# A linear-attention, MoE and selective-scan block on one core: four states of each half summed by TensorE alone, small operands of the attention stage in PSUM

## The chip, the cores and the metric

The program runs on one core of a Trainium2 chip. The metric is the device time of one execution, in microseconds. Three runs of the kernel before took 2339.89, 2334.15 and 2333.06 us (median 2334.15). TensorE is called PE, VectorE DVE, ScalarE ACT, GpSimd POOL and SyncE, which issues most transfers, SP.

## The reference

Input is `x` of 8 sequences x 1024 positions x 128 channels, fp32. Four residual blocks follow each other, each closed by a layer norm:

```
x = LN(x + linear_attention(x))          # 16 heads, relu features with decay
x = LN(x + attention_and_experts(x))     # softmax attention over the 8 sequences, router, 16 experts
x = LN(x + selective_scan(x))            # 2 x 128 inner channels, 16 states
x = LN(x + mlp(x))                       # two gated inputs, two hidden layers of 512, one output
```

The second block has a causal softmax over keys `k <= s` (8 sequences, so up to 8 keys per query), a router (`softmax(ln2 @ W_router)`, the two largest of 16), the place of each token in its expert's buffer (a running count, cut at the capacity), a scatter into the buffers and the experts' MLP. The third block's core is

```
deltaA = exp(delta[..., None] * A);  deltaB_x = delta[..., None] * B[:, :, None, :] * x[..., None]
h = deltaA * h + deltaB_x            # along the 1024 positions, for each channel and each of 16 states
y = einsum('bn,bdn->bd', C, h)       # sum over the 16 states of C_n * h_n
```

## The kernel before, in words

Five stretches follow each other: linear attention (0 to 154 us), the attention stage (154 to 528), the experts (528 to 703), a prologue of the scan stage (to 795), and the scan stage with its tail (795 to 2340).

**Attention stage.** Its work is cut into named steps, `STEP.s` or `STEP.s.k` with sequence `s` and key `k`, and each engine runs them in an order written out by hand (`TENSOR_C`, `SCALAR_C`, `VECTOR_C`, `GPSIMD_C`; `PAIRS` gives the three pairs of PSUM banks to PE's results in turn). A score of a query with a key is a multiply and a reduction per head. Either POOL multiplies (`Q.s.k`, L485, from SBUF copies that ACT made with `QE.s`) and DVE reduces (`S.s.k`, L589), or DVE does both with the query still in PSUM (`D.s.k`, L609 and L589). DVE then does the softmax (`SM` largest score, `SB` subtraction L629, `SS` sums), the layer norms (`X`, `AT`, `HA`, `XF`), the router (`LM`, and `RA` with L667 and L671) and the places (`RB`). POOL multiplies attention weights with values (`V.s.k`, L492), takes the roots of the norms (`R`, L471 and three small instructions) and scatters each token tile into the experts' buffers (`SC.s.t`, L502, two per tile, 128 in all). `SC.s` needs `RB.s`; the experts need all scatters. PE's `RT.s` writes the router's logits.

**Scan stage.** Eight bodies, one for a sequence; bodies 2 to 5 are one loop. A body has 32 units `u` = 16 states x 2 halves of the channels. For each unit ACT makes `dA` (exp, L1192), DVE the product `dBx` into PSUM (L1343) and the scan into `h[u % 4]` (L1355), and POOL multiplies `h` by the row C of the state, in place (L1580). For every odd unit POOL adds the unit before to it (L1586), and PE adds this pair sum into the accumulator bank with two matmuls by the identity (L1640, the piece `+u`; the trace has four records for the two). SP loads the rows B and C of each unit, broadcast over the partitions, into three buffers each, strictly in order: `load_c` (L1127) waits until buffer `u % 3` is free. Between the units each engine does pieces of two other things, by lists `TENSOR`, `SCALAR`, `VECTOR`, `GPSIMD`, `SYNC`: the preparation of the next sequence (gathers `g0` to `g7` of the experts' rows on POOL, `turn`, `u..`, `z..`, `bc`, `dt` on PE) and the MLP of the sequence before (`w1`, `w2`, `h1`, `h2`, `w3`, for halves `a` and `b`, L1711, L1720, L1728). Their results take two PSUM banks in turn.

The buffer of a C row is free again when POOL has multiplied with it. `h[0]` and `h[2]` are free when POOL's pair sum is done (`s_evenfree`), `h[1]` and `h[3]` when PE has added them (`s_oddfree`):

```
if u % 2 == 0:   product.then_inc(s_Cfree[u % RB], 1)
else:            # the pair sum, then s_Cfree, and s_evenfree and s_ch after it
mm.then_inc(s_acc if n == NS - 1 else s_oddfree, 1)          # PE, after the matmuls of the pair
```

## Time and profile before

| | |
|---|---|
| three runs | 2333.06 to 2339.89 us, median 2334.15 |
| the profiled execution | 2342.34 us, of which 2340.5 are the span |
| attention stage | 154 to 528 us |
| scan bodies 0, 1, 2, ... start at | 795, 977, 1162.5, 1338.6, 1526.5, 1702.7, 1889, 2065, end 2223 |
| busy in the span | PE 1751.4, DVE 1526.8, POOL 1511.5, ACT 1158.2 us |

All times below are from the one profiled execution, counted from the start of its span. A line of grouped instructions gives the engine, the operation with its operands, the count, then busy time in total and the mean of one in ns, then the idle time of the engine just before them with what ended most of it. A releaser such as "DVEq L1352" is the semaphore wait at that line in the engine's own sequencer; L1352 is DVE's wait for an odd `h` (or for the accumulator at the first of them), L1350 its wait for an even `h`. PEclk is the granted clock of PE as a part of full speed.

### The profile page before, as it was taken

Reading aid. Unit: us, or ns where it says so; the run is one execution under the profiler, and the core shown is the slowest. Engines: PE = TensorE matmul, PEld = TensorE weight load, DVE = VectorE, ACT = ScalarE, POOL = GpSimd, SP = SyncE. Lnnn points to the kernel's source line nnn. Section 1 sums busy time; section 2 is a strip of 40 time slices with the busy share of each in tenths; the row PEclk is TensorE's granted clock in tenths of the full one; section 3 lists DMA queues with packets and bytes.
Section 4 is the critical chain, followed back from the end, with each engine's and each line's share of the span. In section 5 each row is a group of like instructions: output and inputs, shape, how many; then the busy total and the mean of one; then the engine's idle time right before and its main releaser. Section 6 shows DMA issues by size and latency. Waiting matters only on the chain. (4 is left out here: it accounts for less than half of the span.)

```text
span 2340.5 us, 26290 instructions
## 1 busy us (share of the span) xinstructions
PE 1751.4 (75%) x6264; PEld 963.2 (41%) x6264; DVE 1526.8 (65%) x1984; ACT 1158.2 (49%) x1467; POOL 1511.5 (65%) x978
## 2 busy tenths in 40 slices
...
GB/s 70 200 1 10 44 29 32 53 38 173 158 177 49 91 202 212 239 168 225 190 203 221 194 205 215 170 219 214 186 188 224 182 215 188 205 214 233 181 14 9
DMA packets 119088, 353.42 MB, mean 151 GB/s; under 512 B 17057, under 2 KB 33881, under 8 KB 118688
## 3 DMA queue, kind: packets, MB, share of 16 engines
...
## 5 line engine op out<-in xcount | busy, mean ns | idle before, releaser
L1580 POOL TENSOR_TENSOR m_h<-m_h,m_Cs 128x1024 f32<-128x1024 f32 x256 | 606.1, 2373 | 184.4 <-POOLq L1579 163.3
L1355 DVE TENSOR_TENSOR_SCAN m_h<-m_dA,ps 128x1024 f32<-128x1024 f32 x256 | 585.2, 2286 | 101.8 <-DVEq L1352 81.0
L1640 PE MATMUL ps<-m_h,const 128*128 128x512 f32 x512 | 270.3, 659 | 101.7 <-PEq L1638 101.7
L1343 DVE TENSOR_TENSOR ps<-m_Bs,ps 128x1024 f32<-128x1024 f32 x256 | 313.6, 1225 | 47.3 <-DVEq L1339 40.1
L1192 ACT ACTIVATE m_dA<-m_delta,m_rate 128x1024 f32<-128x1024 f32 x256 | 282.0, 1141 | 57.0 <-ACTq L1189 53.5
L1586 POOL TENSOR_TENSOR m_h<-m_h 128x1024 f32<-128x1024 f32 x128 | 302.6, 2364 | 10.0
L1537 POOL DMA_INDIRECT m_got<-slot_outs,m_slots x128 | 123.9, 968 | 230.4 <-POOLq L1535 189.8
L1720 PE MATMUL ps<-m_hb,wmf 128*128 128x512 f32 x448 | 224.5, 654 | 44.9 <-PEq L1627 40.8
L1720 PE MATMUL ps<-m_ha,wmf 128*128 128x512 f32 x448 | 199.3, 595 | 12.3 <-PEq L1627 9.4
L1640 PEld LDWEIGHTS ps<-m_h,const 128*128 128x128 f32 x512 | 103.9, 210 | 251.0 <-issue 250.9
L1203 ACT ACT_TABLE_LOAD x96 | 123.2, 1283 | 159.6 <-ACTq L1202 158.7
L1720 PEld LDWEIGHTS ps<-m_hb,wmf 128*128 128x128 f32 x448 | 91.9, 210 | 169.3 <-issue 169.3
L502 POOL DMA_INDIRECT slot_rows<-Z,to_row x128 | 127.2, 994 | 52.1 <-issue 38.1
L858 DVE COPY e_ye<-ps 128x640 f32<-128x640 f32 x32 | 26.4, 824 | 185.0 <-DVEq L857 185.0
L1711 PE MATMUL ps<-m_fT,wmf 128*128 128x512 f32 x224 | 116.2, 629 | 29.6 <-PEq L1627 19.7
L1720 PEld LDWEIGHTS ps<-m_ha,wmf 128*128 128x128 f32 x448 | 83.9, 190 | 125.5 <-issue 125.5
L1665 PE MATMUL ps<-m_xT,wmf 128*128 128x512 f32 x256 | 124.7, 639 | 13.5 <-PEq L1627 12.7
L1203 ACT ACTIVATE m_ha<-ps,wmf 128x512 f32<-128x512 f32 x112 | 75.6, 687 | 101.5 <-ACTq L1202 101.0
L1192 ACT ACT_TABLE_LOAD x85 | 109.1, 1283 | 6.5 <-ACTq L1191 3.5
L1398 DVE SCALAR_TENSOR_TENSOR m_x_st<-m_got,wmf,m_x_st 128x128 f32<-128x128 f32 x128 | 83.7, 722 | 32.5 <-DVEq L1395 31.4
L758 PE MATMUL ps<-b_av,const 128*128 128x512 f32 x144 | 78.0, 692 | 17.9 <-POOL b_av L492 13.9
L719 PE MATMUL ps<-wa,b_zT 128*128 128x128 f32 (+1 forms) x512 | 71.3, 298 | 24.5 <-ACTq L523 11.9
...
## 6 DMA issues: line engine op xcount, KB each, us to landing
m_Bs<-bc_rows SPq DMA_DIRECT2D x256, 512.0 KB, 4.9
m_Cs<-bc_rows SPq DMA_DIRECT2D x256, 512.0 KB, 4.1
slot_rows<-a_zeros SPq DMA_DIRECT2D x20, 512.0 KB, 7.5
...
a_x<-x_dram SPq DMA_DIRECT2D x8, 512.0 KB, 4.8
x_res<-X SPq DMA_DIRECT2D x8, 512.0 KB, 2.7
...
```

The source lines that it names most:

```text
L502: nc.gpsimd.indirect_dma_start(slot_rows, bass.IndirectOffsetOnAxis(ap=to_row[:, t, c:c + 1], axis=0), Z2[:, t % (ZS * GT), :], None, boun ...
L1192: nc.scalar.activation(dA[u % RA][:], delta[p][:, u // NS, :], ACT.Exp, scale=rate[:, u:u + 1]).then_inc(s_dA, 1)
L1203: nc.scalar.activation(dst, src, func, **kw).then_inc(done, 1)
L1343: product = nc.vector.tensor_tensor(dBx, Bs[u % RB][:], dxp, ALU.mult)
L1355: nc.vector.tensor_tensor_scan(h[u % 4][:], dA[u % RA][:], dBx, 0.0, ALU.mult, ALU.add)._wait_ge(v_product, 1).then_inc(v_scan, 1)
L1537: nc.gpsimd.indirect_dma_start(got[:, t, k, :], None, slot_outs, bass.IndirectOffsetOnAxis(ap=slots[:, t, k:k + 1], axis=0)).then_inc(q_go ...
L1580: product = nc.gpsimd.tensor_tensor(h[u % 4][:], h[u % 4][:], Cs[u % RB][:], ALU.mult)
L1586: nc.gpsimd.tensor_tensor(h[u % 4][:], h[u % 4][:], h[u % 4 - 1][:], ALU.add)._wait_ge(g_product, 1).then_inc(g_sum, 1)
L1640: mm = nc.tensor.matmul(acc[:, col[c]], ident, h[u % 4][:, col[c]], start=False, stop=n == NS - 1)
L1665: mm = nc.tensor.matmul(to, w_conv[:, j, o * P:(o + 1) * P], xT[:, j + c * BANK:j + (c + 1) * BANK], start=j == 0, stop=j == TAPS - 1)
L1711: nc.tensor.matmul(take(job), f[piece[0:2]][:, k * P:(k + 1) * P], fT[:], start=True, stop=True).then_inc(j_act if piece[1] == "1" else j_ ...
L1720: mm = nc.tensor.matmul(to, f[layer][:, k * HID + o * P:k * HID + (o + 1) * P], src[:, k, :], start=k == 0, stop=k == MB - 1)
```

## The change

Two parts of the program change.

1. Attention stage. The largest score `smax`, the sum `lsum`, the two probabilities `pk` and the places `placed` lie in PSUM instead of SBUF or of another PSUM bank (`pk` and `lsum` now in one bank with `logits`, `placed` and `numbers`; `smax` in the other with `largest` and `hot`). Since `logits` shares a bank with what `RA` and `RB` use, PE's `RT.s` waits for `RB` of the sequence before instead of for `LM`. New orders: POOL makes 9 of the 36 score products instead of 15, DVE 27 instead of 21, ACT makes 5 query copies instead of 7, and the first scatter stands after `V.3.3` instead of after `V.2.2`.
2. Scan stage. States 6, 7, 14 and 15 of each half are `DIRECT`: POOL makes no pair sum for (6, 7) and (14, 15), and PE adds each of the four by itself. There are 32 pair sums fewer in the program, and 8 more matmuls in a body (16 records). For these units the C buffer is given free by PE, after its wait for the product, instead of by POOL. Each `h` buffer has a semaphore of its own. The lists of all engines are new; ACT's switches between function tables 33 times a body instead of 29.

On PE, at the same place of the loop's body (between `z..` and the first gated pieces): `L1640` is an addition into the accumulator, `L1705` T0, `L1711` w1 or w2, `L1686` bc, `L1678` dt, `L1665` and `L1670` u and z. Before:

```order
L1640 MATMUL ps1<-m_h1,const 128x512 x2
L1670 MATMUL ps1<-m_xT,wmf 128x512 x3
L1640 MATMUL ps1<-m_h3,const 128x512 x2
L1665 MATMUL ps1<-m_xT,wmf 128x512 x4
L1686 MATMUL ps1<-m_uu1,wmf 32x512 x2
L1705 MATMUL ps1<-const,m_xf 128x128 x4
L1678 MATMUL ps1<-m_uu1,wmf 128x512 x2
L1711 MATMUL ps1<-m_fT,wmf 128x512
L1640 MATMUL ps1<-m_h1,const 128x512 x2
L1640 MATMUL ps1<-m_h3,const 128x512 x2
L1711 MATMUL ps1<-m_fT,wmf 128x512 x3
```

After, where the same lines are ten lines further on (`L1650`, `L1715`, `L1721`, `L1696`):

```order
L1650 MATMUL ps1<-m_h3,const 128x512 x2
L1650 MATMUL ps1<-m_h1,const 128x512 x2
L1715 MATMUL ps1<-const,m_xf 128x128 x4
L1650 MATMUL ps1<-m_h2,const 128x512 x2
L1721 MATMUL ps1<-m_fT,wmf 128x512 x2
L1696 MATMUL ps1<-m_uu1,wmf 32x512 x2
L1721 MATMUL ps1<-m_fT,wmf 128x512 x2
L1650 MATMUL ps1<-m_h3,const 128x512 x2
L1696 MATMUL ps1<-m_uu1,wmf 32x512 x2
```

The additions +3 and +5 stand ahead of T0, and +6 (of `m_h2` alone) and +7 stand apart, with w1.0a, w1.1a, bc0, w1.2a and w2.0a between them.

On POOL, units 5 to 9 of the loop's body: `L1580` is the product with C (`L1584` after), `L1586` the pair sum (`L1592` after), `L1537` the gathers (`L1541` after). Before:

```order
L1580 TENSOR_TENSOR m_h1<-m_h1,m_Cs2 128x1024
L1586 TENSOR_TENSOR m_h1<-m_h1,m_h0 128x1024
L1580 TENSOR_TENSOR m_h2<-m_h2,m_Cs0 128x1024
L1580 TENSOR_TENSOR m_h3<-m_h3,m_Cs1 128x1024
L1586 TENSOR_TENSOR m_h3<-m_h3,m_h2 128x1024
L1580 TENSOR_TENSOR m_h0<-m_h0,m_Cs2 128x1024
L1537 DMA m_got<-slot_outs,m_slots 128x128 x2
L1580 TENSOR_TENSOR m_h1<-m_h1,m_Cs0 128x1024
L1586 TENSOR_TENSOR m_h1<-m_h1,m_h0 128x1024
```

After:

```order
L1584 TENSOR_TENSOR m_h1<-m_h1,m_Cs2 128x1024
L1592 TENSOR_TENSOR m_h1<-m_h1,m_h0 128x1024
L1541 DMA m_got<-slot_outs,m_slots 128x128 x2
L1584 TENSOR_TENSOR m_h2<-m_h2,m_Cs0 128x1024
L1584 TENSOR_TENSOR m_h3<-m_h3,m_Cs1 128x1024
L1541 DMA m_got<-slot_outs,m_slots 128x128 x2
L1584 TENSOR_TENSOR m_h0<-m_h0,m_Cs2 128x1024
L1541 DMA m_got<-slot_outs,m_slots 128x128 x2
L1584 TENSOR_TENSOR m_h1<-m_h1,m_Cs0 128x1024
L1592 TENSOR_TENSOR m_h1<-m_h1,m_h0 128x1024
```

The sum of `m_h3` and `m_h2` is gone, and gathers that stood together behind unit 9 stand singly between the units.

On POOL in the attention stage, around the first scatter (`L502`, `L505` after): `L492` (`L495`) is a product with values, `L485` (`L488`) a score product, `L469` to `L472` (`L472` to `L475`) a root. Before:

```order
L492 TENSOR_TENSOR b_av0<-b_attn0,b_V0 128x1024
L492 TENSOR_TENSOR b_av1<-b_attn0,b_V0 128x1024
L492 TENSOR_TENSOR b_av2<-b_attn0,b_V0 128x1024
L502 DMA slot_rows<-Z2,to_row 20480x128 x2
L485 TENSOR_TENSOR b_qk1<-b_Q1,wmf 128x1024
L485 TENSOR_TENSOR b_qk2<-b_Q1,wmf 128x1024
L469 TENSOR_SCALAR b_nm1<-b_mv1 128x8
L470 TENSOR_SCALAR b_ve1<-b_mv1 128x8
L471 TENSOR_TENSOR b_rs1<-b_ve1,minus_half 128x8
L472 TENSOR_TENSOR b_nm1<-b_nm1,b_rs1 128x8
L485 TENSOR_TENSOR b_qk0<-b_Q1,wmf 128x1024
L502 DMA slot_rows<-Z2,to_row 20480x128 x8
```

After:

```order
L495 TENSOR_TENSOR b_av0<-b_attn1,b_V0 128x1024
L495 TENSOR_TENSOR b_av1<-b_attn1,b_V0 128x1024
L495 TENSOR_TENSOR b_av2<-b_attn1,b_V0 128x1024
L472 TENSOR_SCALAR b_nm0<-b_mv0 128x8
L473 TENSOR_SCALAR b_ve0<-b_mv0 128x8
L474 TENSOR_TENSOR b_rs0<-b_ve0,minus_half 128x8
L475 TENSOR_TENSOR b_nm0<-b_nm0,b_rs0 128x8
L488 TENSOR_TENSOR b_qk2<-b_Q0,wmf 128x1024
L495 TENSOR_TENSOR b_av0<-b_attn1,b_V0 128x1024
L505 DMA slot_rows<-Z2,to_row 20480x128 x6
```

The four value products of sequence 3 now stand ahead of the first scatter, and fewer score products lie between the scatters.

The diff, with its tables cut:

```diff
-            lg, lmax, lsum, first_of = pb("lg", [P, GT, EXP]), pb("lmax", [P, GT]), pb("lsum", [P, GT]), pb("first_of", [P, GT])
+            lg, lmax, first_of = pb("lg", [P, GT, EXP]), pb("lmax", [P, GT]), pb("first_of", [P, GT])
...
-            logits, shares_bank = PS[1][:, 2 * BANK:2 * BANK + P], PS[1][:, 3 * BANK:4 * BANK]
-            placed, hot = shares_bank[:, 0:P], shares_bank[:, P:3 * P].rearrange("p (k t e) -> p k t e", k=2, e=EXP)
-            largest, numbers = placed.rearrange("p (t e) -> p t e", e=EXP), shares_bank[:, 3 * P:3 * P + EXP]
+            small, shares_bank = PS[1][:, 2 * BANK:3 * BANK], PS[1][:, 3 * BANK:4 * BANK]
+            logits, placed, pk = small[:, 0:P], small[:, P:2 * P], small[:, 2 * P:3 * P].rearrange("p (k t) -> p k t", k=2)
+            numbers, lsum = small[:, 3 * P:3 * P + EXP], small[:, 3 * P + EXP:3 * P + EXP + GT]
+            largest, smax = shares_bank[:, 0:P].rearrange("p (t e) -> p t e", e=EXP), shares_bank[:, 3 * P:4 * P]
+            hot = shares_bank[:, P:3 * P].rearrange("p (k t e) -> p k t e", k=2, e=EXP)
...
-                                pe.wait_ge(c_LM, s)
+                                pe.wait_ge(c_RB, s)
...
+            DIRECT = frozenset([6, 7, 14, 15])
...
-            TENSOR = ("w3.1 +29- +31- turn0 turn1 u00 u01 out0 out1 u10 z00 +1 z01 z10 z11 +3 u11 bc0 T0 dt00 w1.0a +5 +7 "
...
-                      "h2.0a +15 h2.1a h2.2a +17 h2.3a w3.0 w1.0b w1.1b +19 w1.2b w2.0b w1.3b w2.1b w2.2b +21 w2.3b h1.0b "
...
+            TENSOR = ("turn0 +29- +30- +31- w3.1 turn1 u00 u01 u10 out0 out1 z00 z01 +1 u11 z10 dt00 z11 +3 +5 T0 +6 w1.0a "
+                      "w1.1a bc0 w1.2a w2.0a +7 bc1 w1.3a w2.1a dt01 +9 w2.2a w2.3a dt10 dt11 h1.0a h1.1a T1 +11 h1.2a "
+                      "h1.3a +13 +14 h2.0a +15 h2.1a +17 h2.2a h2.3a w3.0 w1.0b +19 w1.1b w1.2b w2.0b w1.3b w2.1b w2.2b "
+                      "w2.3b +21 +22 h1.0b +23 h1.1b h1.2b h1.3b +25 h2.0b h2.1b h2.2b +27 h2.3b").split()
...
-                        if u % 2 == 0:
-                            v.wait_ge(s_evenfree, 1).then_inc(s_evenfree, -1)
-                        elif u % NS != 3:
-                            v.wait_ge(s_oddfree, 1).then_inc(s_oddfree, -1)
+                        if u % NS != 3:
+                            v.wait_ge(s_hfree[u % 4], 1).then_inc(s_hfree[u % 4], -1)
...
-                            g.sem_inc(s_evenfree, 1)
+                            g.sem_inc(s_hfree[summing[0] % 4 - 1], 1)
...
-                            if u % 2 == 0:
+                            if u % NS in DIRECT:
+                                product.then_inc(s_cd, 1)
+                            elif u % 2 == 0:
                                 product.then_inc(s_Cfree[u % RB], 1)
...
-                        pe.wait_ge(s_ch, 1).then_inc(s_ch, -1)
+                        if n in DIRECT:
+                            pe.wait_ge(s_cd, 1).then_inc(s_cd, -1)
+                            pe.sem_inc(s_Cfree[u % RB], 1)
+                        else:
+                            pe.wait_ge(s_ch, 1).then_inc(s_ch, -1)
                         for c in range(2):
                             mm = nc.tensor.matmul(acc[:, col[c]], ident, h[u % 4][:, col[c]], start=False, stop=n == NS - 1)
-                        mm.then_inc(s_acc if n == NS - 1 else s_oddfree, 1)
+                        mm.then_inc(s_acc if n == NS - 1 else s_hfree[u % 4], 1)
```

## Rows read from the trace of the kernel before

**Rows 1.** Stretches: length, busy PE, PEld, DVE, ACT, POOL, then PEclk, DMA share, GB/s.
```profile
154.00:528.00 374.00, 203.54 (x1008) 149.45 (x1008) 253.58 (x572) 107.23 (x191) 270.44 (x243) 0.76 0.08 32
795.00:977.00 182.00, 88.80 (x140) 31.50 (x140) 146.37 (x133) 89.44 (x100) 152.75 (x80) 0.64 0.56 185
1162.50:1889.00 726.50, 609.62 (x1621) 276.77 (x1620) 578.91 (x577) 475.53 (x556) 606.27 (x345) 0.96 0.62 203
```

**Rows 2.** Lines of POOL, attention stage; columns: busy, mean ns, idle before.
```profile
L502 POOL DMA_INDIRECT slot_rows<-Z,to_row x128 | 127.2, 994 | 52.1 <-issue 38.1 <-DVEq L696 13.9
L492 POOL TENSOR_TENSOR b_av<-b_attn,b_V 128x1024 f32<-128x1024 f32 x36 | 70.6, 1986 | 9.2 <-ACT b_attn L566 6.9 <-PE ps L758 2.1
L485 POOL TENSOR_TENSOR b_qk<-b_Q,wmf 128x1024 f32<-128x1024 f32 x15 | 35.0, 2360 | 2.5 <-ACTq L523 2.5
L471 POOL TENSOR_TENSOR b_rs<-b_ve,minus_half 128x8 f32<-128x8 f32 x16 | 26.8, 1673 | 2.9 <-POOLq L462 2.9
```

**Rows 3.** Timeline of POOL: first and last scatter of the attention stage.
```profile
233.94 1.24 POOL L502 DMA_INDIRECT slot_rows<-Z,to_row  x1 [9.37 <-DVEq L696]
...
522.25 0.97 POOL L502 DMA_INDIRECT slot_rows<-Z,to_row  x1 [0.30 <-issue]
```

**Rows 4.** Lines of DVE, attention stage.
```profile
L609 DVE TENSOR_TENSOR b_qd<-ps,wmf 128x1024 f32<-128x1024 f32 x21 | 25.6, 1219 | 7.5 <-DVEq L575 3.8 <-ACTq L523 3.7
...
L589 DVE TENSOR_REDUCE b_score<-b_qk 128x128 f32<-128x1024 f32 x15 | 17.5, 1213 | 2.9 <-POOL b_qk L485 2.1 <-DVEq L575 0.8
...
L629 DVE TENSOR_TENSOR b_attn<-b_score,b_smax 128x128 f32<-128x128 f32 (+7 forms) x8 | 16.7, 2085 | 1.9 <-DVEq L575 1.6
...
L671 DVE TENSOR_TENSOR ps<-b_lg,b_pk 128x128 f32<-128x128 f32 x16 | 12.9, 804 | 2.4
...
L667 DVE TENSOR_TENSOR b_lg<-b_lg,b_lsum 128x128 f32<-128x128 f32 x8 | 7.1, 889 | 1.2
...
L672 DVE SCALAR_TENSOR_TENSOR ps<-ps,const 128x128 f32<-128x128 f32 x16 | 4.8, 299 | 2.4
```

**Rows 5.** Timeline of DVE: one L629 of 1024 elements, attention stage.
```profile
406.91 1.23 DVE L629 TENSOR_TENSOR b_attn<-b_score,b_smax 128x1024 f32<-128x1024 f32 x1 [0.34 <-DVEq L575]
```

**Rows 6.** Lines of scan bodies 2 to 5, 1162.5 to 1889.
```profile
L1580 POOL TENSOR_TENSOR m_h<-m_h,m_Cs 128x1024 f32<-128x1024 f32 x128 | 302.5, 2370 | 51.9 <-POOLq L1579 46.4 <-POOLq L1558 2.4 <-POOLq L1534 2.1
...
L1355 DVE TENSOR_TENSOR_SCAN m_h<-m_dA,ps 128x1024 f32<-128x1024 f32 x128 | 292.6, 2286 | 50.1 <-DVEq L1352 36.3 <-DVEq L1350 9.8
...
L1586 POOL TENSOR_TENSOR m_h<-m_h 128x1024 f32<-128x1024 f32 x65 | 154.6, 2378 | 5.1
...
L1640 PE MATMUL ps<-m_h,const 128*128 128x512 f32 x256 | 122.8, 607 | 11.8 <-PEq L1638 11.8
...
L1203 ACT ACT_TABLE_LOAD x56 | 71.8, 1283 | 82.5 <-ACTq L1202 82.0
```

**Rows 7.** Waits of scan bodies 2 to 5: total, times, longest.
```profile
DVE m_h L1355 <- DVEq L1352: 36.3, 14, 7.1
...
DVE m_h L1355 <- DVEq L1350: 9.8, 3, 3.6
```

**Rows 8.** Timeline of DVE, body 3: the scan of unit 9.
```profile
1396.64 2.29 DVE L1355 TENSOR_TENSOR_SCAN m_h<-m_dA,ps 128x1024 f32<-128x1024 f32 x1 [7.11 <-DVEq L1352]
```

**Rows 9.** Timeline of PE, body 3: four places where it had waited or not.
```profile
1393.68 1.10 PE L1711 MATMUL ps<-m_fT,wmf 128*128 128x512 f32 x2 [1.66 <-PEq L1627]
...
1479.79 6.73 PE L1720 MATMUL ps<-m_hb,wmf 128*128 128x512 f32 x8 [4.12 <-PEq L1627]
...
1496.65 3.60 PE L1720 MATMUL ps<-m_hb,wmf 128*128 128x512 f32 x8
...
1521.77 3.81 PE L1728 MATMUL ps<-wmf,m_hb 128*128 128x128 f32 x32 [2.92 <-PEq L1627]
```

**Rows 10.** The granted clock around the row of 6.73 us.
```profile
1479.00:1486.00 7.00, 6.21 (x8) 2.63 (x9) 6.38 (x4) 0.14 (x1) 5.36 (x3) 0.51 0.76 243
```

**Rows 11.** DMA issues of the C rows in the scan stage.
```profile
m_Cs<-bc_rows SPq DMA_DIRECT2D x256, 512.0 KB, 4.1
```

More of the change, by code:

```diff
@@ L624, in _ @@
                         elif what == "SM":
-                            own(nc.vector.tensor_reduce(smax[:], over_keys(score, s), AX, ALU.max))
+                            own(nc.vector.tensor_reduce(smax, over_keys(score, s), AX, ALU.max))
                         elif what == "SB":
@@ L664, in _ @@
                             v.wait_ge(c_LE, s + 1)
-                            own(nc.vector.tensor_reduce(lsum[:], lg[:], AX, ALU.add))
-                            own(nc.vector.reciprocal(lsum[:], lsum[:]))
+                            own(nc.vector.tensor_reduce(lsum, lg[:], AX, ALU.add))
+                            own(nc.vector.reciprocal(lsum, lsum))
                             own(nc.vector.tensor_tensor(lg[:], lg[:], per_tile(lsum), ALU.mult))
@@ L698, in _ @@
                     own(nc.vector.tensor_scalar(keep, rowf[:], PAST, None, ALU.is_lt))
-                    own(nc.vector.tensor_tensor(gates.rearrange("p t k -> p k t"), pk[:], keep, ALU.mult))
+                    own(nc.vector.tensor_tensor(gates.rearrange("p t k -> p k t"), pk, keep, ALU.mult))
                     own(nc.vector.tensor_tensor(rowf[:], rowf[:], keep, ALU.mult))
@@ L1007, in program @@
             AHEAD = frozenset("g0 g1 g2 g3 g4 g5 g6 g7 mix xroot xnorm".split())
-            TENSOR_0 = ("+1 turn0 turn1 u00 u01 +3 u10 z00 z01 z10 z11 +5 u11 bc0 +7 dt00 dt01 bc1 dt10 dt11 +9 +11 +13 +15 "
-                        "+17 +19 +21 +23 +25 +27").split()
+            TENSOR_0 = ("+1 turn0 turn1 u00 u01 +3 u10 z00 z01 z10 z11 +5 u11 bc0 +6 +7 dt00 dt01 bc1 dt10 dt11 +9 +11 +13 "
+                        "+14 +15 +17 +19 +21 +22 +23 +25 +27").split()
             SCALAR_0 = ("A4 A5 A6 A7 A8 xnorm turn0 turn1 u00 A9 u01 A10 u10 z00 z01 z10 z11 A11 u11 A12 bc0 A13 dt00 dt01 "
@@ L1028, in program @@
+            SCALAR = ("A4 turn0 turn1 A5 u00 ynorm1 u01 A6 A7 A8 A9 A10 u10 z00 z01 u11 z10 norm0 A11 A12 dt00 z11 T0 w1.0a "
[3 rows of a table added]
+                      "h2.3b").split()
+            VECTOR = {0: ["w3.1", "ystats1"], 1: ["G1"], 3: ["out0"], 4: ["out1", "stats"], 9: ["w2.0a"], 10: ["w2.1a"],
+                      11: ["w2.2a", "w2.3a"], 17: ["G0"], 21: ["w3.0", "ystats0"], 22: ["w2.0b"], 23: ["w2.1b"],
                       24: ["w2.2b", "w2.3b"], 25: ["mix"]}
-            GPSIMD = {2: ["yroot1"], 3: ["g0"], 4: ["g1", "g2"], 5: ["g3", "root"], 9: ["g4"], 10: ["g5", "g6", "g7"],
-                      15: ["soft00", "soft10"], 17: ["soft01"], 20: ["soft02"], 21: ["soft11"], 23: ["yroot0"],
-                      26: ["soft12", "xroot"]}
```

49 lines of the change are left out of this document (23 added, 26 removed), and 46 rows, old and new, of tables (GPSIMD_C, SCALAR, SCALAR_C, TENSOR_C).

## The prediction

> **What bounds the kernel now.** I read the busy time by stretch first. In the attention stage (154 to 528) POOL is busy 270 of 374 us, DVE 254; in scan bodies 2 to 5 no engine is full: of 726.5 us PE is busy 609.6, POOL 606.3, DVE 578.9, so 117, 120 and 148 us stand idle, about 29, 30 and 37 per body [rows 1]. A cut on one engine there pays only where another engine waits for it. So I went to the lines and the waits.
>
> In the attention stage the grouped lines of POOL [rows 2] and its timeline [rows 3] show what sets the end: 128 scatters, the first at 233.9, the last over at 523.2. A scatter is 0.97 us with 0.30 of idle time behind it for its issue, so 1.27, 163 us for all. Between first and last lie 289.3 us, which these scatters, 30 value products (1.99), 11 score products (2.36) and 9 roots (1.67, with three small instructions and gaps some 2.8, an estimate) fill to 163.2 + 59.6 + 26.0 + 25.2 = 274.0, so 15.3 us are idle. POOL is the bound from the first scatter on; DVE sets when this first one may start: it waited 9.37 us for DVE.
>
> In the scan stage DVE's scan (2.29 us) waits at two places for a free `h`: 36.3 us at the wait for odd buffers, which PE frees (or, at the first of a half, for the accumulator), 9.8 us at the wait for even ones, which POOL frees: 9.1 and 2.5 us per body [rows 7]. The longest, 7.11 us, is the scan of unit 9 [rows 8]; it waits for PE's addition +5, which on PE stands behind a w1 piece that itself had waited 1.66 [rows 9].
>
> **The attention stage.** The grouped lines of DVE [rows 4] show small multiplications with both inputs in SBUF that take far longer than their size: L671 takes 0.804 on average, while L672 of the same size with an operand in PSUM takes 0.299; L667 0.889; L629, over 36 keys, 16.7 us, where one of 8 keys took 1.23 when undisturbed [rows 5], 0.154 a key, so 5.5. The excess is 16 x 0.505 = 8.1, 8 x 0.59 = 4.7 and 11.2, together 24 us. All three now have one input in PSUM, so I take the 24 off DVE (bounds: nothing, to all of it). Six more D steps add a multiply each, 6 x 1.22 = 7.3. DVE nets -17; POOL loses six score products, 6 x 2.36 = -14.2.
>
> The Trainium skill ("SBUF — State Buffer", Who interferes with whom) says that a DVE instruction with two SBUF inputs and a GpSimd instruction that reads SBUF exclude each other, and that the later one is blocked, whichever it is. The rows of L671 beside L672 agree for DVE. By the rule POOL also gets back the turns it lost; the sum by the rule would be lower by what POOL lost, and the value products' mean gives no sign of more than a microsecond.
>
> On POOL's own path it is less simple. The four products V.3 are now ahead of the first scatter, and of the score products only 3 remain behind it; behind the first scatter stand 26 value products, 3 score products, 7 roots and the scatters: 51.6 + 7.1 + 19.6 + 163.2 = 241.5, with the same 15.3 idle 256.8 us. But the first scatter needs RB.0, and DVE now does more ahead of it: three more D steps (2.43 each, multiply and reduction), two more reductions of 1.21, so 9.7, and one more sequence's norms, softmax and maxima. A sequence's DVE work without scores and excess is (253.6 - 21 x 2.43 - 15 x 1.21 - 24)/8 = 20.0, of which I take three fifths, 12, as its part ahead of LM, RA and RB (an estimate). First scatter 233.9 + 9.7 + 12 = 255.6, end 512.4 instead of 523.2: **-11**. Bounds: -26 if the idle time goes too, +5 if it doubles. DVE finishes its last places far ahead of the last scatter; it does not take over.
>
> RT.s now waits for RB of the sequence before, seven times a trip by way of PE, and behind RT on PE stand the next sequences' projections. No such wait is in the trace; PE's waits for another engine shown here run from 1.66 to 4.12 [rows 9], so 12 to 29 us on DVE, which idles 120 in this stage. I take nothing at the end, as the scatters behind are queued; at most it makes the doubled idle time above.
>
> **The scan stage.** POOL loses four sums a body, 4 x 2.378 = 9.5 us [rows 6]. PE gets 16 records. Eight at full clock run 3.60, so 16 take 7.2. Where they stand: +22 in front of the first h1 piece that PE had waited 4.12 for, +6 and +7 around the place of 1.66, +30 in front of the last layer, which had waited 2.92 [rows 9]. These gaps hold 8.7, so nearly all is hidden; I charge 0.5 per body (bounds 0 and 7.2). ACT gets four more table switches of 1.28, 5.1 us in a body where it is idle 63 [rows 1, 6]: hidden.
>
> The row of 6.73 us ran at a granted clock of 0.51, which is the 1.2 GHz level [rows 10]; the same eight records at full clock take 3.60 [rows 9]. "TensorE: Matmul & The Clock Gate" of the Trainium skill (What's actually happening) says that activity releases a throttle that is there by default. The row agrees; by the rule filling that gap would give back all of the 3.1, by the row alone I cannot tell. I take half, 1.5.
>
> Gains per body: unit 9's wait for +5 (now ahead of T0 and the first w1), about half of the 9.1, say 4.4; the wait for POOL 2.5; half the slow piece 1.5. Paid: w3.1 (3.81) now stands behind turn0 and three additions, and DVE gets its result some 3.3 later; PE's additions 0.5; C loads 1 (a guess between 0 and rival D). Net a gain of 3.6; the ends are a gain of 9.5, all that POOL loses, and a loss of 7.2, all that PE gets. Over bodies 1 to 6: 21.6. Body 0 has no MLP; POOL is busy 152.8 of 182.0, PE 88.8 [rows 1], so I take half of the 9.5 there, 5; body 7 about 1. Scan: **-27**.
>
> Sum: -11 - 27 = -38, of the profiled 2342.3 (span 2340.5 and 1.8 around it) 2304. That execution stands 8.2 above the median of the runs, so 2334.2 - 38 = **2296**.
>
> **Rivals.** A: POOL paces the scan stage. For: it is one of the two busiest there, and products and sums alone are 457 of its 606 us [rows 6]. Then all of 9.5 comes back: 8 x 9.5 + 11 = 87, 2247. Against: its products waited 46.4 us for `h` [rows 6], so it often waits for DVE.
>
> B: The scan stage gives nothing, as the bodies are set by the chain of MLP and preparation pieces over all engines; what goes from POOL turns into idle time. For: three engines idle 29 to 37 a body. Then -6 to -11: 2323 to 2328.
>
> C: PE paces. It is the busiest in bodies 2 to 5 (84%) [rows 1]. Then the 7.2 of each body lies open: 8 x 7.2 = 58, less 11: 2381.
>
> D, slower by one mechanism: the C buffer of a direct unit is freed by PE, where POOL freed it. SP loads in strict order, so the load for units 9, 10, 17, 18, 25, 26 and the next body's 0 and 1 and every load behind it stand until PE comes by. A buffer is wanted again three units on, at DVE's closest spacing of 2.29 + 1.22 [rows 4, 6] 3 x 3.51 = 10.5 us, less the product's own 2.37 and the landing 4.1 [rows 11]: PE may be 4.0 late. From there it decides. Between +6 and +7 stand three w1 pieces, a bc piece and a w2: 12 records at 0.45, 5.4, and with one wait as that of 1.66 7.1 us. If the two of a pair are late by 2.5 to 4 together beyond the slack at each of four places (an estimate), 10 to 16 per body come up, 80 to 128; with -38 left of the rest 2376 to 2424. Against: additions that end a body stand together, and near unit 9 DVE waited, so its spacing is wider.
>
> **Numbers.** Main 0.45 (own range 2278 to 2322), A 0.17, B 0.18, C 0.10, D 0.10. No change that a measurement can tell is 0.3%, 7 us: 2327 to 2341. Faster is main, A and about half of B: 0.70; the same 0.10; slower C and D: 0.20. The range takes half of A and the near edge of C and D: 2250 to 2350.
>
> **What would show it.** L671, L667 and L629 at 0.3, 0.3 and near 0.15 a key; first scatter near 256 and last near 512; the pair sums 96 instead of 128 and the bodies 3 to 4 us shorter, body 0 five; the scan of unit 9 without its 7 us; the first h1 piece at 3.6. Wrong it is if the scan's waits name B or C rows that were not there (D), if PE has no idle time in front of h1 and the bodies are longer (C), or if POOL idles 9 more per body at the same length (B).

## The result

The changed kernel takes 2324.88 us (median of 5 runs, 2319.85 to 2326.89), the kernel before 2333.46 (5 runs): ratio 0.9944, 95% interval [0.9929, 0.9959]. It is faster, by 8.6 us between the medians and 13 by the ratio, where 38 were forecast. The profiled execution has a span of 2325.1 us. Both profiled executions are slower than the medians, that of before by 8.9 us and that of after by 2.0, so differences of a few microseconds between two profiles say little.

The stretches that answer to [rows 1]; the columns are length, then busy time of PE, its weight loads, DVE, ACT and POOL:

```profile
154.00:515.00 361.00, 210.03 (x1008) 158.46 (x1008) 244.74 (x578) 106.35 (x190) 254.00 (x237) 0.74 0.09 33
786.00:966.00 180.00, 93.93 (x158) 35.48 (x159) 146.83 (x131) 90.73 (x102) 145.70 (x77) 0.71 0.56 187
1145.20:1878.90 733.70, 632.81 (x1699) 291.21 (x1699) 565.86 (x576) 499.75 (x572) 566.69 (x328) 0.96 0.59 202
```

The scan stage begins at 786 instead of 795. From there the time runs as before: bodies 2 to 5 take 733.7 us where they took 726.5, body 0, forecast 5 us shorter, takes 180 where it took 182, and from the first scan of body 0 to the last of body 7 it is 1422.3 us in this profile and 1423.2 in that of before. POOL is busy 39.6 us less in the four bodies, PE 23.2 more.

The attention stage did what was forecast. Its first and last scatter, beside [rows 3]:

```profile
256.64 1.24 POOL L505 DMA_INDIRECT slot_rows<-Z,to_row  x1 [1.15 <-DVEq L699]
...
510.22 0.97 POOL L505 DMA_INDIRECT slot_rows<-Z,to_row  x1 [0.30 <-issue]
```

Forecast were 255.6 for the first and 512.4 for the end; the end is 511.2. The three small operations on DVE lost their excess (L632, L674 and L670 are L629, L671 and L667 of [rows 4]), but two others, which still have everything in SBUF, gained some:

```profile
L685 DVE TENSOR_TENSOR_SCAN b_earlier<-b_run_on,b_marked 128x144 f32<-128x144 f32 x8 | 9.6, 1201 | 1.2
L632 DVE TENSOR_TENSOR b_attn<-b_score,ps 128x128 f32<-128x128 f32 (+7 forms) x8 | 6.0, 755 | 2.1 <-DVEq L578 2.0
L674 DVE TENSOR_TENSOR ps<-b_lg,ps 128x128 f32<-128x128 f32 x16 | 4.7, 296 | 2.3
L698 DVE CAST to_row<-b_rowf 128x16 uint32<-128x16 f32 x8 | 4.0, 502 | 1.2
L670 DVE TENSOR_TENSOR b_lg<-b_lg,ps 128x128 f32<-128x128 f32 x8 | 2.3, 286 | 1.2
```

In the kernel before, these two others read:

```profile
L682 DVE TENSOR_TENSOR_SCAN b_earlier<-b_run_on,b_marked 128x144 f32<-128x144 f32 x8 | 5.3, 666 | 1.2
L695 DVE CAST to_row<-b_rowf 128x16 uint32<-128x16 f32 x8 | 1.4, 178 | 1.2
```

So 23.7 us left the three lines (16.7 + 12.9 + 7.1 to 6.0 + 4.7 + 2.3), and 6.9 came up in the other two. In the trace of the change the four L685 that take 0.95 us or more and the three L698 that take 0.45 or more all run while POOL does a product. The longest:

```profile
377.15 2.84 DVE L685 TENSOR_TENSOR_SCAN b_earlier<-b_run_on,b_marked 128x144 f32<-128x144 f32 x1
```

The scan stage, lines of bodies 2 to 5, beside [rows 6] and [rows 7] (busy and mean ns, then idle before); L1584 is POOL's product, L1359 the scan, L1592 the pair sum, L1650 PE's additions, L1413 the w2 pieces on DVE:

```profile
L1584 POOL TENSOR_TENSOR m_h<-m_h,m_Cs 128x1024 f32<-128x1024 f32 x128 | 302.6, 2372 | 78.8 <-POOLq L1583 58.9 <-POOLq L1528 14.8 <-POOLq L1581 2.1
L1359 DVE TENSOR_TENSOR_SCAN m_h<-m_dA,ps 128x1024 f32<-128x1024 f32 x128 | 292.7, 2286 | 36.7 <-DVEq L1356 32.8
L1592 POOL TENSOR_TENSOR m_h<-m_h 128x1024 f32<-128x1024 f32 x48 | 113.0, 2354 | 3.8
L1650 PE MATMUL ps<-m_h,const 128*128 128x512 f32 x320 | 156.6, 619 | 18.7 <-PEq L1645 9.8 <-PEq L1648 8.9
L1413 DVE SCALAR_TENSOR_TENSOR m_hb<-ps,wmf,m_ha 128x512 f32<-128x512 f32 x32 | 23.7, 750 | 53.9 <-DVEq L1412 53.5
```

The pair sums are fewer, and POOL's products stand idle 78.8 us instead of 51.9. In all POOL is idle 167 us of these four bodies, where it was 120: the relief is idle time. The wait of the scans went from 50.1 to 36.7. The wait of w2 is what grew. Two rows of before and two of after, from the views of waits (total, times, longest); L1697 and L1707 are the out pieces on PE:

```profile
DVE m_hb L1409 <- DVEq L1408: 24.1, 28, 3.4
...
PE ps L1697 <- PEq L1617: 10.1, 4, 2.5
```
```profile
DVE m_hb L1413 <- DVEq L1412: 53.5, 24, 7.9
...
PE ps L1707 <- PEq L1623: 23.8, 4, 9.6
```

The scan of unit 9 in body 3, which had waited 7.11 us [rows 8], starts at once, and the next instruction of DVE waits longer than that for w2.0a:

```profile
1376.16 2.29 DVE L1359 TENSOR_TENSOR_SCAN m_h<-m_dA,ps 128x1024 f32<-128x1024 f32 x1
1386.37 0.75 DVE L1413 SCALAR_TENSOR_TENSOR m_hb<-ps,wmf,m_ha 128x512 f32<-128x512 f32 x1 [7.92 <-DVEq L1412]
```

### The profile page after: what moved, and what is told of

Its sections match the earlier page's. It is cut to its first block and busy times, and to the rows that moved or that the text cites. A ratio compares the mean times of both kernels' runs of the same rounds, so it can differ in the third digit from the quotient of the medians.

```text
span 2325.1 us, 26474 instructions
## 1 busy us (share of the span) xinstructions
PE 1789.6 (77%) x6392; PEld 994.5 (43%) x6392; DVE 1501.9 (65%) x1990; ACT 1202.9 (52%) x1498; POOL 1417.1 (61%) x940
## 5 line engine op out<-in xcount | busy, mean ns | idle before, releaser
L1584 POOL TENSOR_TENSOR m_h<-m_h,m_Cs 128x1024 f32<-128x1024 f32 x256 | 606.4, 2375 | 227.7 <-POOLq L1583 180.8
L1359 DVE TENSOR_TENSOR_SCAN m_h<-m_dA,ps 128x1024 f32<-128x1024 f32 x256 | 585.3, 2286 | 75.7 <-DVEq L1356 67.6
L1650 PE MATMUL ps<-m_h,const 128*128 128x512 f32 x640 | 330.1, 649 | 96.7 <-PEq L1648 74.1
L1541 POOL DMA_INDIRECT m_got<-slot_outs,m_slots x128 | 124.3, 971 | 234.9 <-POOLq L1539 193.2
L1650 PEld LDWEIGHTS ps<-m_h,const 128*128 128x128 f32 x640 | 129.4, 209 | 273.7 <-issue 273.4
L1592 POOL TENSOR_TENSOR m_h<-m_h 128x1024 f32<-128x1024 f32 x96 | 225.8, 2352 | 7.5
L1730 PE MATMUL ps<-m_hb,wmf 128*128 128x512 f32 x448 | 198.4, 594 | 11.9 <-PEq L1633 11.9
L1721 PE MATMUL ps<-m_fT,wmf 128*128 128x512 f32 x224 | 125.2, 674 | 35.6 <-PEq L1623 25.1
L505 POOL DMA_INDIRECT slot_rows<-Z,to_row x128 | 125.5, 980 | 43.0 <-issue 40.6
L1730 PEld LDWEIGHTS ps<-m_hb,wmf 128*128 128x128 f32 x448 | 84.0, 190 | 122.9 <-issue 122.9
L1675 PE MATMUL ps<-m_xT,wmf 128*128 128x512 f32 x256 | 116.9, 610 | 8.0 <-PEq L1633 7.3
L722 PE MATMUL ps<-wa,b_zT 128*128 128x128 f32 (+1 forms) x512 | 80.2, 321 | 30.0 <-ACTq L526 13.3
L1413 DVE SCALAR_TENSOR_TENSOR m_hb<-ps,wmf,m_ha 128x512 f32<-128x512 f32 x56 | 41.3, 750 | 81.7 <-DVEq L1412 81.0
L1402 DVE SCALAR_TENSOR_TENSOR m_x_st<-m_got,wmf,m_x_st 128x128 f32<-128x128 f32 x128 | 72.5, 637 | 32.5 <-DVEq L1399 31.4
```

The costliest lines, as they stand in the source:

```text
L505: nc.gpsimd.indirect_dma_start(slot_rows, bass.IndirectOffsetOnAxis(ap=to_row[:, t, c:c + 1], axis=0), Z2[:, t % (ZS * GT), :], None, boun ...
L1359: nc.vector.tensor_tensor_scan(h[u % 4][:], dA[u % RA][:], dBx, 0.0, ALU.mult, ALU.add)._wait_ge(v_product, 1).then_inc(v_scan, 1)
L1541: nc.gpsimd.indirect_dma_start(got[:, t, k, :], None, slot_outs, bass.IndirectOffsetOnAxis(ap=slots[:, t, k:k + 1], axis=0)).then_inc(q_go ...
L1584: product = nc.gpsimd.tensor_tensor(h[u % 4][:], h[u % 4][:], Cs[u % RB][:], ALU.mult)
L1592: nc.gpsimd.tensor_tensor(h[u % 4][:], h[u % 4][:], h[u % 4 - 1][:], ALU.add)._wait_ge(g_product, 1).then_inc(g_sum, 1)
L1650: mm = nc.tensor.matmul(acc[:, col[c]], ident, h[u % 4][:, col[c]], start=False, stop=n == NS - 1)
```

## The experiments

All ratios are to the kernel before, with 95% intervals. 0.1% is 2.3 us. In these runs the kernel before has medians of 2339.1 to 2340.3 us.

| run | ratio | interval |
|---|---|---|
| the change | 0.9944 | 0.9929 to 0.9959 |
| e1 attention alone | 0.9959 | 0.9944 to 0.9974 |
| e2 scan alone | 1.0006 | 0.9992 to 1.0019 |
| e3 direct states in the old order | 1.0074 | 1.0061 to 1.0087 |
| e4 new order, no direct states | 1.0097 | 1.0081 to 1.0113 |
| e5 as e3, C freed by POOL | 1.0049 | 1.0033 to 1.0066 |
| e6 the change, C freed by POOL | 0.9947 | 0.9931 to 0.9962 |
| e7 the change, w3.1 first | 0.9922 | 0.9902 to 0.9941 |
| e8 the change, T0 ahead | 0.9965 | 0.9955 to 0.9975 |
| e9 POOL's relief alone | 0.9952 | 0.9935 to 0.9970 |
| e10 PE's load alone | 1.0174 | 1.0157 to 1.0191 |
| e11 as e7, u10 evicted early | 0.9888 | 0.9869 to 0.9907 |
| e12 attention orders alone | 0.9989 | 0.9976 to 1.0003 |
| e13 the change, even additions left out | 0.9927 | 0.9913 to 0.9940 |
| e14 as e11, direct 14 and 15 only | 0.9840 | 0.9825 to 0.9855 |
| e15 as e11, direct 6 and 7 only | 0.9891 | 0.9875 to 0.9908 |
| e16 as e11, w2 together | 0.9898 | 0.9882 to 0.9914 |
| e17 as e11, +6 behind w1 | 0.9875 | 0.9857 to 0.9894 |
| e18 the change, direct 14 and 15 only | 0.9892 | 0.9873 to 0.9911 |

**Where the gain is: e1, e2.** The two halves of the diff apart.

> The attention stage of the changed kernel, the scan stage of the kernel before. The last scatter of the changed kernel ends at 511 us instead of 523, its scan stage is as long as before. If the whole measured gain is the attention stage's: 8 to 13 us faster than before, 2321 to 2326. If the scan stage had given something back as well: less than half of that.

> The scan stage of the changed kernel, the attention stage of the kernel before. Theory 1 (the length of a body is set by the chain of MLP pieces over two PSUM banks, and POOL's relief turns into idle time): within 4 us of before. Theory 2 (the relief of POOL is real, 9.5 us a body, and is hidden in the comparison by something that the two stages share): 20 us or more faster than before.

The attention stage alone gives 9.6 us of 2339, the scan stage nothing that can be measured. The two add up to the change within their intervals, so theory 2 falls.

**Direct states and order apart: e3, e4.** e3 keeps the old lists:

```diff
-w3.1 +29- +31- turn0 ... w1.0a +5 +7 ... h1.3a +13 h2.0a +15 ... h1.0b +23
+w3.1 +29- +30- +31- turn0 ... w1.0a +5 +6 +7 ... h1.3a +13 +14 h2.0a +15 ... h1.0b +22 +23
```

e4 has the new lists with `DIRECT = frozenset([])`.

> The kernel before with the four direct states alone: 32 pair sums less on POOL, the additions +6, +14, +22 and +30 right in front of +7, +15, +23 and +31, every other piece where it was. Theory 1 (chain of MLP pieces): the MLP chain is nearly untouched, PE gets 7 us a body, POOL's waits of 2.5 us a body go: between 10 us faster and 10 us slower. Theory 3 (POOL's relief is worth its 9.5 us a body, and the new lists lose it again): 27 to 76 us faster.

> The new lists of the scan stage with no direct state: all 128 pair sums on POOL, no piece +6, +14, +22, +30; the attention stage is the one before. Theory 1: POOL has 30 us of idle time in a body, so the sums mostly fit: within 15 us of before, up to 15 slower. Theory 3 (the new lists lose what the direct states gain): 27 to 76 us slower than before.

Both theories missed both runs. The direct states cost 17 us in the old order, and the new order costs 23 us without them; together they come out even (e2). So neither has a price that holds without the other: with the direct states the new order is 16 us faster than the old one (e3 against e2), and in the new order the direct states are worth 21 us (e4 against e2). The trace of e3 shows one reason for the loss in the old order. A C load is issued (SPq), the scan of unit 0 is done, and the product that needs both starts only as the row lands (a C load takes 4.5 us there by the median):

```profile
1529.97 0.33 SPq L1132 DMA_DIRECT2D m_Cs<-bc_rows  x1
```
```profile
1529.76 2.29 DVE L1355 TENSOR_TENSOR_SCAN m_h<-m_dA,ps 128x1024 f32<-128x1024 f32 x1
```
```profile
1534.29 2.35 POOL L1580 TENSOR_TENSOR m_h<-m_h,m_Cs 128x1024 f32<-128x1024 f32 x1 [7.90 <-POOLq L1579]
```

This is unit 0 of a body. L1579 is POOL's wait for the C row, the last of its two waits ahead of a product, and the profile names it also where the scan came last; so the waits were set against the ends of the scans and the issues of the loads. In e3 POOL stands idle 11.3 us a body ahead of units 0 and 25, whose loads were issued 4.1 to 5.1 us ahead of the product. Most of that is a wait for the scan; 4.8 us a body lie beyond the 0.5 us in which a product otherwise follows its scan. In the kernel before no product waits for its C row. That is rival D.

**Who frees the C buffer: e5, e6.** In both:

```diff
                             if u % NS in DIRECT:
-                                product.then_inc(s_cd, 1)
+                                product.then_inc(g_product, 1)
+                                g.wait_ge(g_product, 1).then_inc(g_product, -1)
+                                g.sem_inc(s_Cfree[u % RB], 1)
+                                g.sem_inc(s_cd, 1)
...
-                            pe.sem_inc(s_Cfree[u % RB], 1)
```

> As e3_direct_in_old_order, but for the direct units POOL itself gives the C buffer free as soon as its product is done (it waits for the product, then tells SP and PE). PE has the same additions at the same places. Theory D (C buffers that wait for PE hold up SP's queue; e3 shows POOL waiting 11 us a body for C rows that it never waited for before): the waits for C go, and the kernel is 0 to 20 us faster than before, 17 to 37 faster than e3. Theory C (the 16 added records of PE are what costs): as e3, 10 to 17 us slower than before.

> The changed kernel, with the C buffers of the direct units given free by POOL as in e5. In its trace the loads are issued up to 6.5 us late at unit 10, but the rows still land 0.9 us or more ahead of their product. If that slack is all there is to it: as the changed kernel, ratio 0.992 to 0.997 to before. If theory D costs there too: 8 us or more faster than the changed kernel, ratio below 0.991.

In e5 the waits for C are gone, and 0.25% with them (6 us, net of POOL's standing until its own product is done, which the edit adds); 11 us of the 17 stay, as theory C had it. In the new order the same edit gives nothing: rival D is real, is worth 6 us in the old order, and costs nothing that can be told from zero in the new one.

**Relief and load apart: e9, e10.** e9 is e5 without PE's matmuls of the even direct states; e10 is the kernel before with

```diff
+                        if n in (7, NS - 1):
+                            for c in range(2):
+                                nc.tensor.matmul(acc[:, col[c]], ident, h[u % 4][:, col[c]], start=False, stop=False)
```

> As e5_old_order_C_freed_by_POOL, but PE leaves out the matmuls of the four even direct states of a half (6 and 14 of each half are missing in the sum): POOL has its 32 pair sums less, PE has as many matmuls as in the kernel before, at the same places. Theory C (the 16 added records of PE are what made e5 12 us slower, POOL's relief is worth nothing): as before, within 5 us. Theory 3 (POOL's relief is worth something, and PE's records took more than that): 10 us or more faster than before.

> The kernel before, and PE adds the pair sums of states 7 and 15 of each half twice (so these states count double in the sum): 16 more records a body at the places of +7, +15, +23, +31, everything else as before. Theory C (PE's records are on the path wherever they stand in the old order): 8 to 20 us slower than before. Theory 1 as I had it in the prediction (they lie in PE's idle time): within 4 us of before.

Bodies 2 to 5 of e9, and of e10, beside 726.5 us in [rows 1]:

```profile
1157.90:1884.60 726.70, 609.27 (x1632) 279.37 (x1632) 574.30 (x577) 475.90 (x555) 567.78 (x329) 0.96 0.63 204
```
```profile
1166.10:1917.00 750.90, 644.60 (x1697) 296.22 (x1697) 576.51 (x576) 477.09 (x557) 608.11 (x345) 0.95 0.61 197
```

With POOL 38.5 us less busy the four bodies are as long as before. What e9 gains (11 us by the ratio; its profiled execution is 6 us shorter than that of before) lies outside them: bodies 0, 1 and 7 are 10.5 us shorter together and body 6 is 2.0 longer. With PE 35 us more busy the four bodies are 24.4 us longer, and the whole program 41, 5 a body, twice what theory C expected. Of the two engines that are equally busy in [rows 1], the old order follows PE's added work and hardly follows POOL's relief.

Two things are not told apart. The doubled additions of e10 stand between a pair sum and the release of its odd `h` buffer or of the accumulator, so the 41 us hold that later release too; e5 against e9, where the added matmuls are those of the even states, gives 23. And what POOL's relief is worth hangs on the rest: 11 us alone, 29 from e10 to e5 where PE has its 16 records more in both (at other places), and in the new order 21 us from e4 to e2, though PE gets its records there as well.

**PE's load in the new order: e13.** The changed kernel, where PE only waits and releases for the even direct states:

```diff
+                        if n in DIRECT and n % 2 == 0:
+                            pe.sem_inc(s_hfree[u % 4], 1)
+                            return
```

> The changed kernel, PE leaves out the matmuls of the four even direct states (6 and 14 of each half are missing in the sum); POOL, the orders and the waits as in the changed kernel. PE has as many records as before the change. Theory C (PE's load paces in the new order too; e5 against e9 lost 22 us for the same records in the old order): 10 to 25 us faster than the changed kernel, ratio to before 0.984 to 0.990. If the new order hides them: within 4 us of the changed kernel, 0.992 to 0.996.

0.9927 against 0.9944, the intervals overlap: the records of the even states, which cost 23 us in the old order (e5 against e9), cost 4 in the new one by the two ratios, which can't be told from nothing. The new order hides most of them.

**Places where the new order waits: e7, e8, e11, e16.** Each moves one or two names in the lists of the changed kernel:

```diff
# e7 (PE)
-turn0 +29- +30- +31- w3.1 turn1
+w3.1 +29- +30- +31- turn0 turn1
# e8 (PE)
-z11 +3 +5 T0 +6 w1.0a w1.1a
+z11 T0 +3 +5 w1.0a +6 w1.1a
# e11: e7, and (ACT)
-u01 A6 A7 A8 A9 A10 u10 z00
+u01 u10 A6 A7 A8 A9 A10 z00
# e16: e11, and (PE, ACT)
-w2.0a +7 bc1 w1.3a w2.1a dt01 +9 w2.2a w2.3a        w1.2a A13 bc1 A14 w1.3a dt01
+w2.0a +7 w1.3a w2.1a bc1 w2.2a +9 w2.3a dt01        w1.2a w1.3a A13 bc1 A14 dt01
```

> The changed kernel with one piece moved on PE: w3.1 first in the body, ahead of +29, +30, +31 and turn0, as in the kernel before. DVE's wait for w3.1 (2.8 us a body) goes down by about 1, the accumulator of the last half is done up to 3.8 us later and with it G1, out0 and the MLP chain. Theory 1 (the MLP chain paces): 0 to 20 us slower than the changed kernel. A theory in which DVE's own stall there counts: up to 8 us faster.

> The changed kernel with T0 moved on PE ahead of the additions +3 and +5, and w1.0a ahead of +6. In body 4 of its trace the norm that T0 needs was done at 1549.2, T0 ran at 1558.0, after the addition that waited for POOL's sum of pair 5; the bank of T0 is free from 1554.1. Theory 1 (the MLP chain paces the first half of the body): T0 about 4 us earlier, up to 24 us faster than the changed kernel over six bodies. If the banks and ACT's order behind T0 take it back: within 4 us of the changed kernel.

> e7_after_last_layer_first with one more change: ACT empties the bank of u10 before it makes A6 to A10, not behind them, which also takes two switches of its table out. In the trace of the changed kernel out1 waits 4.7 us on PE for this bank (23.8 us over four bodies in that wait). Theory 1 (the MLP chain paces the first half): out1 4 to 5 us a body earlier, 10 to 30 us faster than e7, ratio to before 0.980 to 0.988. If PE's own load paces (theory C): the time goes into the next wait of PE, within 6 us of e7, 0.990 to 0.995.

> e11 with the pieces w1.3a, w2.1a, w2.2a and w2.3a closer together on PE and ACT (bc1 and dt01 behind them, A13 and A14 behind w1.3a, one change of table pair less on ACT). In the changed kernel DVE waits 5.0 us a body for w2.1a and w2.2a and 6.6 for w2.0a. Theory 1 (MLP chain paces the first half): 2 to 4 us a body, 14 to 28 us faster than e11. Theory C (PE's load paces): within 5 us of e11.

e7 gives at most a little (0.9922, its interval overlaps that of the change), and not the loss that theory 1 asked for. e8 is 5 us slower by the ratios, with intervals that just overlap; neither of its expectations had that. Waits of bodies 2 to 5, first e16, then e8:

```profile
DVE m_h L1359 <- DVEq L1356: 53.6, 21, 7.9
DVE m_hb L1413 <- DVEq L1412: 35.2, 24, 8.2
```
```profile
DVE m_h L1359 <- DVEq L1356: 57.4, 16, 8.7
DVE m_hb L1413 <- DVEq L1412: 29.5, 24, 4.3
```

Against 32.8 and 53.5 in the change, e8 takes 24 us from the wait for w2 and gives 25 to the scans, which now wait for the additions that T0 was moved past. e16, with the chain tight, takes 14 from the 49.5 that e11 waits for w2, and gives 16 to the 37.4 of its scans. In both, DVE stands still about as long, elsewhere: theory 1, that the chain from T0 to w2.3a paces by itself, falls. Both edits moved additions back as well, so what a shorter chain gives without that is not shown. What did help is e11. PE at the out pieces of one body, the change and then e11:

```profile
1533.42 3.25 PE L1707 MATMUL ps<-wmf,m_gate 128*128 128x128 f32 x16 [4.71 <-PEq L1623]
```
```profile
1519.78 3.73 PE L1707 MATMUL ps<-wmf,m_gate 128*128 128x128 f32 x32
```

out1 no longer waits for the bank that ACT left full behind five dA; 0.9888 against 0.9922 of e7, 8 us, with intervals that just overlap, and between the two expectations: the piece counts, but not for all that it waited.

**Which pair is worth it: e14, e15, e18, e17.** e14 and e15 are e11 with `DIRECT` of 14 and 15, or of 6 and 7, alone; e18 is the changed kernel with 14 and 15 alone; e17 moves +6:

```diff
-+3 +5 T0 +6 w1.0a w1.1a bc0
++3 +5 T0 w1.0a w1.1a +6 bc0
```

> e11 with DIRECT of 14 and 15 alone: no +6 and +22, POOL sums pair (6, 7) again, 8 records less on PE, 4.8 us more on POOL a body. Theory C: PE's load goes down by 3.6 us a body, and POOL has 39 us idle there: 5 to 20 us faster than e11, ratio 0.980 to 0.987. If the direct pair (6, 7) is what lets the new order run (its sum would again stand between +5 and +7 on POOL): 5 to 15 us slower than e11.

> e11 with DIRECT of 6 and 7 alone: no +14 and +30, POOL sums pair (14, 15) again. Theory C alone: as e14, 5 to 20 us faster than e11. But the last pair of a half is what G0 and G1 and the MLP chain behind them wait for; e4 without direct states had DVE waiting 7.5 us a body for w3.1 behind +31. By that 0 to 15 us slower than e11.

> The changed kernel with DIRECT of 14 and 15 alone: no +6 and +22, everything else as in the change. As between e11 and e14 9 to 14 us faster than the changed kernel, ratio to before 0.9885 to 0.9905, if what the pair (6, 7) costs does not hang on the two moves of e7 and e11; within 4 us of the changed kernel, 0.992 to 0.996, if its cost was hidden there behind w3.1 and the bank of u10.

> e11 with one piece moved: +6 behind w1.0a and w1.1a on PE instead of in front of them; all four direct states stay. In the traces of the changed kernel and of e11 +6 waits 1.5 to 2.3 us for POOL's product of unit 6 with w1.0a behind it, though what w1.0a reads is there. If this place is what the pair (6, 7) costs: 6 to 14 us faster than e11, ratio 0.983 to 0.9865. If it is the pair's load on PE or its hold on the C buffers: within 4 us of e11, 0.987 to 0.9905.

Without the direct pair (6, 7) the kernel is 11 us faster on e11, and 12 on the change itself. Without the pair (14, 15) it is as e11. PE around T0 in the change, and in e14:

```profile
1371.11 1.96 PE L1650 MATMUL ps<-m_h,const 128*128 128x512 f32 x4 [2.27 <-PEq L1648]
1372.90 0.60 PE L1715 MATMUL ps<-const,m_xf 128*128 128x128 f32 x4
1375.81 2.62 PE L1650 MATMUL ps<-m_h,const 128*128 128x512 f32 x4 [2.31 <-PEq L1645]
1378.22 2.96 PE L1721 MATMUL ps<-m_fT,wmf 128*128 128x512 f32 x4
```
```profile
1361.36 0.60 PE L1715 MATMUL ps<-const,m_xf 128*128 128x128 f32 x4
1362.98 1.96 PE L1721 MATMUL ps<-m_fT,wmf 128*128 128x512 f32 x4 [1.02 <-PEq L1633]
```

L1645 is the wait for the product of a direct unit: +6 stops PE for 2.31 us, and w1.0a comes 5.3 us behind T0's start where e14 needs 1.6. But moving +6 alone (e17) gives 3 us of the 11, inside the noise of e11. So the place of +6 is at most a part. PE's matmuls of all even direct states (e13, 4 us) and the C buffers (e6, nothing) were each tried in the changed kernel and don't make up the 12 us either; what the pair costs beyond these is open. e14 is the fastest kernel of the study: 2301.59 us.

**The attention stage: e12.** The new lists with the small operands in SBUF and RT behind LM, as before.

> The kernel before with only the new orders of the attention stage (9 score products on POOL, first scatter after V.3.3); the small operands stay in SBUF, RT waits for LM as before. By the sum of the prediction POOL's path alone gives the 11 us, and the 24 us that DVE loses to the small products only matter ahead of the first scatter, where one sequence's part of them (3 us) stands: 6 to 12 us faster than before. If the operands in PSUM are what gives the gain: within 4 us of before, or slower.

0.9989: the orders alone give nothing that can be told from zero. POOL's scatters and value products and three lines of DVE in e12:

```profile
L502 POOL DMA_INDIRECT slot_rows<-Z,to_row x128 | 126.1, 985 | 42.1 <-issue 40.9 <-DVEq L696 1.2
L492 POOL TENSOR_TENSOR b_av<-b_attn,b_V 128x1024 f32<-128x1024 f32 x36 | 70.2, 1978 | 31.8 <-PE ps L758 18.3 <-ACT b_attn L566 13.5
```
```profile
L667 DVE TENSOR_TENSOR b_lg<-b_lg,b_lsum 128x128 f32<-128x128 f32 x8 | 12.5, 1560 | 1.2
L671 DVE TENSOR_TENSOR ps<-b_lg,b_pk 128x128 f32<-128x128 f32 x16 | 11.1, 695 | 2.4
L629 DVE TENSOR_TENSOR b_attn<-b_score,b_smax 128x128 f32<-128x128 f32 (+7 forms) x8 | 6.1, 759 | 2.1 <-DVEq L575 2.0
```

The value products wait 31.8 us there, against 9.2 in [rows 2], and the last scatter starts at 523.4 as before. With the operands in PSUM as well (e1) that wait is 21.4 and the last scatter starts at 511.5. The first scatter starts at 257.4 in e12 and at 257.8 in e1, so these 12 us lie behind it.

L629 takes 6.1 us in e12 with its operand still in SBUF, where it took 16.7: the orders alone freed it. In the kernel before, two of its eight runs were the long ones, this one of 6 keys and one of 7, and both stood beside three of POOL's products:

```profile
328.88 6.57 DVE L629 TENSOR_TENSOR b_attn<-b_score,b_smax 128x768 f32<-128x768 f32 x1
```

L667 and L671 together take 23.6 us in e12 and 7.0 with the operands in PSUM. So of the 23.7 us that left the three lines, 10.6 are owed to the orders. The operands in PSUM are worth the 16.6 on the other two lines, which in the new orders would have taken more than before.

The old orders with the operands in PSUM weren't tried. They can't run as they stand: RT.7 would wait for RB.6, which on DVE stands behind LM.7, and LM.7 needs RT.7.

## Why the prediction came out as it did

**Attention stage, forecast -11: right in size, on a working with a gap.** First scatter 256.6 for 255.6, end 511.2 for 512.4, e1 9.6 us. The excess of 24 us was there and went, though the operands in PSUM took only 16.6 of it away and the orders the rest (e12). I put the gain on POOL's path alone and let the 24 us count only ahead of the first scatter; e12 shows that with the operands in SBUF POOL's shorter path fills with waits for its value products, behind the first scatter. The orders alone give nothing; whether the operands alone would is not shown. DVE's net of -17 came out -8.8, mainly because 6.9 us came up on L685 and L698. That the sum met the measured 10 us all the same was in part luck. The Trainium skill ("SBUF — State Buffer", Who interferes with whom) names a DVE instruction with two SBUF inputs, and copies and casts in some modes, as those that contend with GpSimd; the trace agrees: L685 is of the first kind and went from 666 to 1201 ns, L698 is a cast and went from 178 to 502, and their long runs stand beside POOL's products.

**Scan stage, forecast -27, measured nothing that can be told from zero (e2): this is what failed**, in three terms.

1. PE's records, charged 0.5 us a body as hidden in gaps of 8.7. In the old order they cost 23 us in the program, 3 a body (e5 against e9), and 5 a body where they also hold back a release (e10). It was the sum of four gaps by size, not by place; that an addition doesn't fit a gap unless its operand is there is argued, not measured. In the new order they are nearly hidden (e13: 4 us in the program, within the noise), so the term itself came true there. What the new order costs for that was not in my sum at all: without direct states it is 23 us slower than the old one (e4). How much of this is left in the change no run tells, as the direct states and the order are worth more together than apart.
2. The gains on DVE's waits, 4.4 and 2.5 us a body, counted as time saved. The wait of unit 9 went, as forecast, and came back as the wait for w2.0a one instruction on: over the four bodies the scans wait 13.4 us less and w2 29.4 more. POOL's relief alone, in the old order, is worth nothing in the middle bodies and 11 us in the program (e9).
3. Half of the slow h1 piece, 1.5 a body. h1.0b runs in 3.60 us as the prediction asked, but the clock's fall moved in front of it; the row below them is the stretch of the first two of these pieces, with the granted clock, 0.67, third from its end:

```profile
1463.71 3.75 PE L1721 MATMUL ps<-m_fT,wmf 128*128 128x512 f32 x4 [3.12 <-PEq L1623]
1467.26 4.53 PE L1650 MATMUL ps<-m_h,const 128*128 128x512 f32 x8
1471.62 3.60 PE L1730 MATMUL ps<-m_hb,wmf 128*128 128x512 f32 x8
```
```profile
1463.70:1471.80 8.10, 8.09 (x13) 3.57 (x14) 7.68 (x7) 2.31 (x2) 6.64 (x6) 0.67 0.49 169
```

Four records in 3.75 where four at full clock take 1.96, eight in 4.53 where eight take 3.60: 2.7 us are lost where it was 3.1 [rows 9]. PE had waited 3.12 us in front of them, where it had waited 4.12 in front of the slow piece before. +22 stands behind PE's wait, not in it. "TensorE: Matmul & The Clock Gate" of the Trainium skill (What's actually happening) has the throttle as the default that activity releases; the trace agrees, as the wait is still there and so is the fall.

**The rivals.** B's time came (2323 to 2328; measured 2324.9), and so did its sign: POOL idles some 12 us more per body and the bodies are no shorter. Its reason, the chain of MLP pieces, is not shown: e8 and e16 shortened it and gained nothing, e11 shortened the out piece ahead of it and gained 8 us. C, that PE paces, came near in the old order (41 us by e10 or 23 by e5 against e9, forecast 58 without the 11) and was wrong for the change. D happened: in the old order 6 us (e3 against e5), in the change nothing that can be told from zero (e6). A, that POOL paces, asked for all of 9.5 us a body; e9 gives 11 us in the program.
